# Attention kernel: normalised q written by GpSimd alone, key/value projection and null transpose at later heads

## The edit

`KV_AT` goes from 3 to 4 and `NULL_AT` from 3 to 6. The null transpose goes from bank m1 to bank m0, and its low half becomes the first thing VectorE does in its head. The semaphore `q_norm_twice` and VectorE's write of `q_norm` are gone: one GpSimd instruction of twice the elements writes both copies. The whole diff:

```diff
--- before.py
+++ after.py
@@ -49,7 +49,7 @@
 
 
 
-    X_AT, KV_AT, NULL_AT, KT_AT = 1, 3, 3, 11
+    X_AT, KV_AT, NULL_AT, KT_AT = 1, 4, 6, 11
     Q_AT = ((5, 5, 6, 6), (8, 8, 8, 9))
     Q_DONE = (6, 9)
     OUT_AT, OUT_DONE = (9, 10, 10, 11, 12, 12, 13, 14), 14
@@ -131,7 +131,7 @@
         xTh_ready, kv_copied, k_sq = sem("xTh_ready"), sem("kv_copied"), sem("k_sq")
         q_copied = [sem(f"q_copied{i}") for i in range(2)]
         k_hl_lo, k_norm2c_done, k_rnorm_done = sem("k_hl_lo"), sem("k_norm2c_done"), sem("k_rnorm_done")
-        q_norm_twice, oT_used = sem("q_norm_twice"), sem("oT_used")
+        oT_used = sem("oT_used")
         q_made, q_sq, norm2_done = ([sem(f"{n}{i}") for i in range(2)] for n in ("q_made", "q_sq", "norm2_done"))
         qTh_ready, kTh_ready, null_pT_ready = sem("qTh_ready"), sem("kTh_ready"), sem("null_pT_ready")
         exp_done, null_e_done, pT_even, oTh_ready = sem("exp_done"), sem("null_e_done"), sem("pT_even"), sem("oTh_ready")
@@ -339,11 +339,8 @@
                     last.then_inc(xT_made, 1)
                 if h == NULL_AT and down:
                     need(pe, null_p_done, 4 * O + 4)
-                    if up:
-                        need(pe, xTl_ready, U + 1)
-                    else:
-                        need(pe, z_done, O)
-                    nc.tensor.transpose(m1[0:96, 2 * P:3 * P], null_p[:, oj % 2].rearrange("p a h -> p (a h)"), ident[:]).then_inc(null_pT_made, 1)
+                    need(pe, qTl_ready, min(4 * U, 4 * TILES))
+                    nc.tensor.transpose(m0[0:96, 0:P], null_p[:, oj % 2].rearrange("p a h -> p (a h)"), ident[:]).then_inc(null_pT_made, 1)
                 if h == KV_AT and up:
                     need(pe, xTl_ready, U + 1)
                     for c in range(DC):
@@ -354,9 +351,9 @@
                         if h == Q_AT[half][c] and up:
                             if c == 0 and half:
                                 need(pe, qTl_ready, 4 * U)
+                                need(pe, null_pT_ready, U - 1)
                             elif c == 0:
                                 need(pe, kv_copied, U + 1)
-                                need(pe, null_pT_ready, U - 1)
                             cols = slice(half * HALF, (half + 1) * HALF)
                             last = three(bank[:], xT_h[:, c, :], xT_l[:, c, :], wq_h[:, c, cols], wq_l[:, c, cols], c == 0, c == DC - 1)
                             if c == DC - 1:
@@ -369,7 +366,6 @@
                     if h == QT_AT[i] and real(b, j, QT_TILE[i]):
                         V = tile_of(*where(b, j, QT_TILE[i]))
                         need(pe, q_norm_done, 4 * V + i + 1)
-                        need(pe, q_norm_twice, 4 * V + i + 1)
                         if i == 0:
                             need(pe, k_hl_lo, V + 1)
                         else:
@@ -496,10 +492,8 @@
                 if real(b, j, -1) and h == NULL_AT:
                     ob, oj = where(b, j, -1)
                     need(act, null_pT_made, tile_of(ob, oj) + 1)
-                    if up:
-                        need(act, kv_made, U + 1)
                     need(act, out_made, tile_of(ob, oj))
-                    nc.scalar.activation(null_pT[:], m1[0:96, 2 * P:3 * P], ACT.Copy).then_inc(null_pT_hi, 1)
+                    nc.scalar.activation(null_pT[:], m0[0:96, 0:P], ACT.Copy).then_inc(null_pT_hi, 1)
                 if up and h == KV_AT:
                     need(act, kv_made, U + 1)
                     need(act, v_copied, U - 1)
@@ -511,7 +505,6 @@
                     if up and h == Q_DONE[half]:
                         need(act, q_made[half], U + 1)
                         need(act, q_norm_done, 4 * U - 2 + 2 * half)
-                        need(act, q_norm_twice, 4 * U - 2 + 2 * half)
                         nc.scalar.activation(q_raw[:, half * HALF:(half + 1) * HALF], bank[:], ACT.Copy).then_inc(q_copied[half], 1)
                         need(act, q_copied[half], U + 1)
                         nc.scalar.activation(bank[:], bank[:], ACT.Square).then_inc(q_sq[half], 1)
@@ -637,6 +630,10 @@
             def step(b, j, h):
                 up, (ub, uj) = real(b, j, 1), where(b, j, 1)
                 U = tile_of(ub, uj)
+                if real(b, j, -1) and h == NULL_AT + 1:
+                    ob, oj = where(b, j, -1)
+                    need(dve, null_pT_hi, tile_of(ob, oj) + 1)
+                    lo_half(nc.vector, null_pT[32:64, :], m0[32:64, 0:P], null_pT[32:64, :]).then_inc(null_pT_ready, 1)
                 if up and h == X_AT + 1:
                     need(dve, xTh_ready, U + 1)
                     lo_half(nc.vector, xT_l[:].rearrange("p c n -> p (c n)"), m1[:], xT_h[:].rearrange("p c n -> p (c n)")).then_inc(xTl_ready, 1)
@@ -679,12 +676,6 @@
                     nc.vector.scalar_tensor_tensor(k_norm[:], kv[:, uj % 2, 0:DH].unsqueeze(1).to_broadcast([P, 2, DH]),
                                                    rnorm[:, uj % 2, H:H + 1], qk_scale[:].unsqueeze(1).to_broadcast([P, 2, DH]),
                                                    ALU.mult, ALU.mult).then_inc(k_norm_done, 1)
-                if real(b, j, -1) and h == NULL_AT + 1:
-                    ob, oj = where(b, j, -1)
-                    need(dve, null_pT_hi, tile_of(ob, oj) + 1)
-                    if up:
-                        need(dve, kv_copied, U + 1)
-                    lo_half(nc.vector, null_pT[32:64, :], m1[32:64, 2 * P:3 * P], null_pT[32:64, :]).then_inc(null_pT_ready, 1)
                 if up and h == KT_AT + 1:
                     hl, hm = new_keys(uj)
                     need(dve, kTh_ready, U + 1)
@@ -692,15 +683,6 @@
                     need(dve, mask_loaded, 16 * (ub + 1))
                     need(dve, k_hl_lo, U + 1)
                     nc.vector.tensor_scalar(hm[DH:P, :], mask_u8[DH:P, uj * P:(uj + 1) * P], 1.0, -MASKED, ALU.subtract, ALU.mult).then_inc(kTl_ready, 1)
-                for i in range(4):
-                    if h == NORM_AT[i] and real(b, j, NORM_TILE[i]):
-                        vb, vj = where(b, j, NORM_TILE[i])
-                        V = tile_of(vb, vj)
-                        need(dve, rnorm_done, 2 * V + i // 2 + 1)
-                        need(dve, qT_made, 4 * V + i - 1)
-                        slot = slice(4 * (i % 2), 4 * (i % 2) + 4)
-                        nc.vector.tensor_tensor(q_norm[:, slot, 0, :], q_raw[:, 4 * i * DH:4 * (i + 1) * DH].rearrange("p (a d) -> p a d", d=DH),
-                                                rnorm[:, vj % 2, 4 * i:4 * i + 4].unsqueeze(2).to_broadcast([P, 4, DH]), ALU.mult).then_inc(q_norm_done, 1)
                 if real(b, j, 2):
                     lb, lj = where(b, j, 2)
                     L = tile_of(lb, lj)
@@ -812,8 +794,10 @@
                         need(pool, rnorm_done, 2 * V + i // 2 + 1)
                         need(pool, qT_made, 4 * V + i - 1)
                         slot = slice(4 * (i % 2), 4 * (i % 2) + 4)
-                        nc.gpsimd.tensor_tensor(q_norm[:, slot, 1, :], q_raw[:, 4 * i * DH:4 * (i + 1) * DH].rearrange("p (a d) -> p a d", d=DH),
-                                                rnorm[:, vj % 2, 4 * i:4 * i + 4].unsqueeze(2).to_broadcast([P, 4, DH]), ALU.mult).then_inc(q_norm_twice, 1)
+                        heads = q_raw[:, 4 * i * DH:4 * (i + 1) * DH].rearrange("p (a d) -> p a d", d=DH)
+                        nc.gpsimd.tensor_tensor(q_norm[:, slot, :, :], heads.unsqueeze(2).to_broadcast([P, 4, 2, DH]),
+                                                rnorm[:, vj % 2, 4 * i:4 * i + 4].unsqueeze(2).unsqueeze(3).to_broadcast([P, 4, 2, DH]),
+                                                ALU.mult).then_inc(q_norm_done, 1)
                 if up and h == KV_AT + 2:
                     need(pool, k_norm2c_done, U + 1)
                     nc.gpsimd.tensor_tensor(rnorm[:, uj % 2, H:H + 1], norm2c[:, uj % 2, H:H + 1], neg_half[:, 0:1], ALU.pow).then_inc(k_rnorm_done, 1)
```

## What the kernel has to compute

```
xn  = layernorm(x) * g_norm
q   = (xn @ Wq) as 16 heads of 64        # 512 x 1024
k, v = halves of xn @ Wkv                # one head of 64, shared by all 16
k, v = [null_kv row; k], [null row; v]   # one extra "null" key and value
q, k = l2norm(q) * q_scale, l2norm(k) * k_scale
sim = 8 * q k^T + relative_position_bias + null_bias
sim = masked where key is later than query, or by the mask
out = softmax(sim) @ v
x   = x + layernorm(concat_heads(out) @ Wout) * g_out
```

## Baseline

| | |
|---|---|
| time, median of 3 runs | 2221.42 us (2220.19 to 2223.04) |
| the profiled execution's own time | 2222.24 us |
| its span in the profile | 2220.4 us |
| mean granted TensorE clock, share of full speed | 0.987 |
| TensorE busy (matmul) | 2006.1 us, 90% |
| VectorE busy | 1794.7 us, 81% |
| ScalarE busy | 1321.0 us, 59% |
| GpSimd busy | 1219.8 us, 55% |
| chain that ended last | PE 74%, DVE 15%, issue 8% |

### Its profile

How to read it: one execution, slowest core, us unless ns; L and a number is a source line. 1 busy time by engine, 2 the same in 40 slices (tenths; PEclk the granted TensorE clock), 3 DMA queues, 4 the chain that set the end, 5 groups by cost and what they waited for, 6 DMA issues and landing times.

```text
span 2220.4 us, 39653 instructions
## 1 busy us (share of the span) xinstructions
PE 2006.1 (90%) x11320; PEld 1500.5 (68%) x11320; DVE 1794.7 (81%) x5271; ACT 1321.0 (59%) x3973; POOL 1219.8 (55%) x1552
## 2 busy tenths in 40 slices
PE   4589999999999999999999999999999999999997
PEld 1267676776777677677767777677766767676775
DVE  6468788888878888887888888788888888888885
ACT  2156566666656666665666656566666656666564
POOL 0055555565565556565565556556555655655563
PEclk9789999999999999999999999999999999999999
DMA  4200000000000000000000000000000000000000
GB/s 135 92 1 21 11 21 21 11 21 20 16 16 20 13 19 21 20 10 21 20 12 20 21 20 11 21 20 12 20 21 12 19 21 20 12 20 21 11 16 15
DMA packets 28405, 48.60 MB, mean 22 GB/s; under 512 B 4368, under 2 KB 6928, under 8 KB 28192
## 3 DMA queue, kind: packets, MB, share of 16 engines
q1 hardware_dynamic: 28192, 46.07, 6.8%
HBM read 29.24 MB, written 16.82 MB: 21 GB/s over the span
## 4 chain that ended last, share of the span: by engine, by line
PE 74%; DVE 15%; issue 8%; DMA 1%; ACT 1%; SPq 1%; DVEq 0%; POOL 0%; ACTq 0%
PE bank L418 13%; PE bank L325 12%; PE bank L327 12%; PE bank L326 12%; PE bank L403 9%; PE bank L436 6%; PE bank L437 5%; DVE probs L737 4%; PE bank L378 2%; DVE probs L662 2%; DVE q_l L222 2%; DVE xT_l L222 2%; DVE q_norm L702 1%; DVE null_pT L222 1%; PE bank L315 1%
## 5 line engine op out<-in xcount | busy, mean ns | idle before, releaser
L549 ACT ACTIVATE probs<-probs,neg_max 128x512 f32<-128x512 f32 (+3 forms) x1024 | 575.6, 562 | 617.7 <-DVE neg_max L737 613.8
L737 DVE CUSTOM_DVE_ANT_0 probs<-bank,bias,neg_null_s 128x512 f32<-128x512 f32 (+3 forms) x1024 | 559.1, 546 | 289.2 <-PE bank L437 240.7
L806 POOL TENSOR_TENSOR probs<-probs,rden 128x1024 f32<-128x1024 f32 (+3 forms) x512 | 642.2, 1275 | 0.0
L403 PE MATMUL bank<-ident,probs 128*128 128x128 f32 x2560 | 454.9, 276 | 21.5 <-DVE probs L662 7.7
L802 POOL TENSOR_TENSOR null_p<-null_e,rden 128x12 f32<-128x12 f32 x256 | 53.5, 209 | 686.7 <-DVE rden L753 686.6
L403 PEld LDWEIGHTS bank<-ident,probs 128*128 128x128 f32 x2560 | 318.4, 141 | 82.1 <-issue 28.5
L418 PE MATMUL bank<-probs,v 128*64 128x512 f32 x1280 | 303.7, 603 | 22.0 <-issue 22.0
L490 ACT ACTIVATE probs<-bank 128x512 f32<-128x512 f32 (+3 forms) x512 | 215.0, 420 | 146.5 <-PE bank L418 144.8
L436 PE MATMUL bank<-k_hl,q_hh 128*128 128x256 f32 (+2 forms) x768 | 292.5, 381 | 0.0
L325 PE MATMUL bank<-wq_h,xT_h 128*128 128x512 f32 x512 | 224.9, 439 | 50.1 <-DVE null_pT L222 49.7
L437 PE MATMUL bank<-k_hm,q_l 128*128 128x256 f32 (+2 forms) x768 | 260.7, 339 | 0.0
(11 more groups left out here) (135 smaller groups left out, 3843.3 us busy)
## 6 DMA issues: line engine op xcount, KB each, us to landing
x_in<-in_x SPq DMA_DIRECT2D x64, 256.0 KB, 2.9
out<-y SPq DMA_DIRECT2D x64, 256.0 KB, 3.2
probs<-bias_table SPq DMA_DIRECT2D x4, 1024.0 KB, 10.1
probs<-in_L_cond_Wq SPq DMA_DIRECT2D x1, 2048.0 KB, 13.6
probs<-in_L_cond_Wout SPq DMA_DIRECT2D x1, 2048.0 KB, 14.9
bias<-in_L_cond_w SPq DMA_DIRECT2D x1, 1024.0 KB, 9.6
mask_u<-in_mask_BxS_bf SPq DMA_DIRECT2D x16, 64.0 KB, 3.0
bias<-in_L_cond_b SPq DMA_DIRECT2D x2, 256.0 KB, 6.6
```

Source lines behind the costliest of these rows:

```text
L403: last = nc.tensor.transpose(pT_bank[hh % 2][:, k * P:(k + 1) * P], probs[:, s % TR, k * P:(k + 1) * P], ident[:])
L549: nc.scalar.activation(probs[:, (T * H + e) % TR, 0:n], probs[:, (T * H + e) % TR, 0:n], ACT.Exp, bias=neg_max[:, ej % 2, e:e + 1], scale= ...
L737: nc.vector.tensor_tensor_reduce(out=probs[:, (T * H + h) % TR, 0:n], in0=score_bank[(j * H + h) % SR][:, 0:n], in1=bias[:, h, S - n:S], s ...
L806: nc.gpsimd.tensor_tensor(probs[:, at:at + 2, 0:n], probs[:, at:at + 2, 0:n], rden[:, qj % 2, lo:lo + 2].unsqueeze(2).to_broadcast([P, 2, ...
```

## Forecast, written ahead of the run

TensorE, 90% busy, bounds most of a tile, but waits for VectorE at heads 14 to 5. Of 1.4 us a tile, less 0.2 to 0.4 in new waits, about 1.1 x 64 = 70 us gained: 2150 us, 8 in 10 between 2118 and 2190.

## On the chip

New time over old: 0.9881, so faster.

With the change the kernel took 2194.82 us (median of 4 runs, 2193.84 to 2196.53) against 2221.14 us before: ratio 0.9881, 95% interval 0.9864 to 0.9898, so 26.3 us or 1.2% faster. The forecast was 2150 us, with 2118 as the lower and 2190 as the upper bound: the direction was right, and the gain was little more than a third of the 71 us forecast.

A forecast was written before the change was run, and what follows sets the result against it.

The forecast's parts named there:

- VectorE's relief: Heads 14 to 5: VectorE loses its copy of normalised q, its crowded stretch becoming some 1.5 us shorter a tile.
- the removed waits: TensorE's waits for x's low half (37.8 us) and the null low half (49.7 us), together 87.5 us, 1.4 a tile.
- the new waits at heads 6 and 8: Null transpose waits for last q low half, q's second half for null low half: 0.2 to 0.4 us a tile.
- GpSimd's price: GpSimd's normalised q pieces take 1.04 us for 0.618, about 108 us more, mostly falling into its idle time.
- The rival: GpSimd's later normalised q delays q transposes in every piece: 108 us on, 87.5 off, 2242 us; slower given 0.13.

## Afterwards

### Why the prediction was right in direction and wrong in size

The main cause: the gain comes from the q copies, and the moves take part of it back. With only the q copies given to GpSimd, the kernel took 2173.4 us against 2220.6 us, 47.2 us faster; with only the two moves (the key/value projection to head 4, the null transpose to head 6) it took 2243.4 us, 22.8 us slower. The forecast counted the moves as the profit and put VectorE's relief at nothing; the runs show the reverse of both.

- **Failed step: the removed waits were booked as gain.** The forecast said that TensorE's waits for x's low half and for the null low half, 87.5 us in all, would go, and that about 70 us of them would stay gained. (A low half is what VectorE makes from a matrix less its rounded high half.) They did go. But TensorE then waited for what stood next in the queues of ScalarE and VectorE: 49.2 us in place of 5.2 for ScalarE's probability copies at head 4, 24.8 us in place of 0.4 for its copy of k/v at head 5, and 11.7 us for the null low half at head 8. So 87.5 us of old waits were traded for 80.1 us of new ones, in the matmul rows. In the tile with j = 3 the k/v projection was done at 1117.35 us and was copied at 1118.94 us, since an exponential and a copy stood before it in ScalarE's queue.
  The Trainium skill, page "PSUM — Partial Sum Buffer", section "Engine vs sequencer instructions", says that the queues of ScalarE, VectorE and GpSimd are strict first in, first out. This trace agrees, with those 1.59 us.
- **Mis-sized: the new waits at heads 6 and 8.** The forecast gave 0.2 to 0.4 us a tile for them and did not name ScalarE's copies at all. The wait at head 6 came to 0.7 us in the whole run, but the start of head 8's scores alone lost 0.44 us a tile, 28 us in all, because the null low half, though first in its head, stood behind the score operation of the head before. The whole of it lies in one place: from the start of the probability transpose before it to the start of the first matmul of q's second half 2.0 us went by in all before the change, 30.1 us after it, and 4.4 us with the null low half one instruction earlier. The 11.7 us of the wait row are the smaller figure because that row counts from the modelled end of the transpose.
- **Failed too: VectorE's relief was put at nothing.** The forecast saw VectorE's copy of q, 1.00 us and 0.58 us beside GpSimd, as a crowding of heads 14 to 5 of some 1.5 us a tile, but gave it no gain of its own in the sum. It gave 47.2 us when made alone: the value matmuls' wait fell from 22.0 to 1.0 us, the first q projection's for the null low half from 49.7 to 33.5 us, and the q transposes' for the low half of q from 12.4 to 1.9 us. With the moves alone the value matmuls' wait stayed at 22.8 us. In the changed kernel's tiles with j = 1 and 2 the gain sits between head 15 and the next head 0, ahead of the two waits, at heads 3 and 5, that the forecast added up.
- **Shown by reordering.** The new waits are a matter of one place in a queue. With the null low half one instruction earlier on VectorE the changed kernel took 2170.0 us; with ScalarE's k/v copy ahead of one exponential 2167.6 us; with both 2146.9 us. That this lies 3 us below the 2150 us forecast is chance: of those 75.6 us the q copies give 47.2 alone, which the forecast left out, and the moves with both reorderings give the other 28.4, not 70. A third reordering, one exponential behind two copies, was worth another 0.87% on top of the k/v copy alone.
- **Right: GpSimd's price.** 1.04 us a piece was forecast and 1.040 us is the median. The pieces took 83.7 us more and not 108, since the old ones, 157 of 256 of them beside VectorE's, took 713 ns on average and not the median of 618; GpSimd's other work shrank by 15 us, so that its busy time rose by 68.7 us. The rival, GpSimd holding up the q transposes in every piece, did not happen: 16 matmul waits, 5.7 us. The forecast's reason, that the transposes come two heads later, holds for the last piece alone; by the constants the others have three or four.

What stays open: whether the kernel with the q copies alone would gain as much from a reordering of its own. It still has the old waits, 37.7 us for x's low half and 33.5 us for the null low half, and no run tried to shorten them without the moves.

### What to carry to other kernels

A wait in the profile says who came last, not what the time would be without it: before booking it as gain, look at what the same consumer needs next and where that stands in its producer's queue. When an operation is moved later, move its evacuation with it, ahead of instructions that nobody waits for; here two such places were worth 48 us, nearly twice the change itself. And split a change of several parts before judging it: one half of this one was worth -47 us, the other +23 us.

### What the hardware showed that was not expected

VectorE gave up 188.5 us of normalised q, yet its busy time fell by only 107.5 us. Three small operations between SBUF tiles grew, and account for 60 of the missing 81 us; the rest was not traced. VectorE's groups after (count | busy us, mean ns | idle before):

```profile
L676 DVE SCALAR_TENSOR_TENSOR k_norm<-kv,rnorm,qk_scale 128x128 f32<-128x128 f32 x64 | 48.0, 750 | 0.0
...
L685 DVE TENSOR_SCALAR k_hm<-mask_u 64x128 fp32r<-64x128 uint8 x48 | 32.4, 674 | 5.1
...
L685 DVE TENSOR_SCALAR k_first<-mask_u 64x128 fp32r<-64x128 uint8 x16 | 16.6, 1040 | 1.7
```

Before they took 352, 237 and 224 ns. With the q copies alone k_norm stayed at 352 ns and the mask writes rose to 594 and 996 ns; so k_norm's price comes with the move of the projection, which puts it a head later, and the mask writes' with GpSimd's longer piece. x's low half, which VectorE makes from PSUM, took 686 ns in both. It depends on the GpSimd operation beside which they run: before, 63 of 64 k_norm ran wholly inside a GpSimd power of 128x8 and took 352 ns all the same; after, 62 of 64 run beside GpSimd's scaling of the probabilities and take 763 ns on average, 342 to 1199.

How such an operation stretches can be read in the kernel with the moves alone, timeline of a tile with j = 3:

```profile
1135.30 2.90 POOL L799 TENSOR_TENSOR probs<-probs,rden 128x768 f32<-128x768 f32 x2
...
1137.28 1.19 DVE L695 TENSOR_TENSOR q_norm<-q_raw,rnorm 128x256 f32<-128x256 f32 x1
1138.15 0.80 POOL L808 TENSOR_TENSOR q_norm<-q_raw,rnorm 128x256 f32<-128x256 f32 x1
```

VectorE's piece, 0.42 us in the median there, was issued while GpSimd worked through its two scalings, and ended at 1138.47, 0.27 us after they did (1138.20); GpSimd's piece, begun just then, took 0.80 us in place of 0.62. It looks as if each waited for the other rather than sharing. The Trainium skill, page "SBUF — State Buffer", section "SBUF: two separate sides", says that a GpSimd operation and a VectorE operation that reads two SBUF inputs (against a GpSimd operation that reads SBUF) or is in a mode that uses both ports exclude each other from a shared port pair, for a whole instruction. These rows agree, but the 352 ns of k_norm, which reads two SBUF inputs, inside a power that reads SBUF do not; no run here isolated the cause.
